# A two-layer graph block on 16 graphs: degrees turned by an identity product, a reciprocal row kept in eight copies, a new order of the steps, halves for the first and the last graph

## What was changed

The adjacency load and the mask come in two halves with a semaphore each, and `mask_done` counts halves. `sum_degrees` takes 128 neighbouring columns as weights where it took every fourth. For graphs from 2 on the clamped 128 x 4 degrees are turned by one product with the identity to 4 x 128 in the same PSUM bank, inverted there, written to DRAM as a row in eight copies, and each copy is read by sixteen partitions. PE begins with 28 transposes of the identity. The first graph's h0 is normalised, rounded and aggregated in halves; the last graph's second layer runs in halves of 256 columns, the second half in the first layer's PSUM banks, and its rest is done by VectorE instead of GpSimd. The order of instructions is new on every engine, the DMA queue included.

```diff
+            def raise_clock():
+                pe.wait_ge(constants_set, 1)
+                for i in range(28):
+                    nc.tensor.transpose(deg_ps[:, i % K * P:(i % K + 1) * P], ident[:], ident[:])
+
+            def aggregate_first_hi(half):
...
+                for k in range(half * K // 2, (half + 1) * K // 2):
+                    nc.tensor.matmul(agg_ps[0][:], h0_hi[0][:, k, :], mask[0][:, k, :], start=(k == 0), stop=False)
...
             def sum_degrees(b):
-                wait(pe, deg_done, b)
+                wait(pe, rdeg_done, b)
...
-                        mm = nc.tensor.matmul(deg_ps[:, c:c + 1], halves[:, k, c, :, 1], ones[:],
+                        mm = nc.tensor.matmul(deg_ps[:, c:c + 1], halves[:, k, c * P:(c + 1) * P, 1], ones[:],
...
+            def transpose_degree(b):
+                pe.wait_ge(deg_done, b + 1)
+                nc.tensor.transpose(deg_ps[0:K, P:2 * P], deg[b % TWO][:], ident[:]).then_inc(deg_transposed, 1)
...
             def invert_degree(b):
...
+                    dve.wait_ge(deg_transposed, b - PROMPT + 1)
+                    wait(dve, rdeg_saved[b % TWO], 16 * transfers(b - TWO, TWO))
+                    nc.vector.reciprocal(rdegT[b % TWO][:], deg_ps[0:K, P:2 * P]).then_inc(rdeg_done, 1)
...
             def save_rdeg(b):
                 sp.wait_ge(rdeg_done, b + 1)
-                sp.dma_start(rdeg_all[b].rearrange("(q c) -> q c", c=K), rdeg[b % TWO][:]
+                sp.dma_start(rdeg_all[b].rearrange("r (c q) -> c r q", q=P),
+                             rdegT[b % TWO][:].rearrange("c (a q) -> c a q", a=1).to_broadcast([K, COPIES, P])
                              ).then_inc(rdeg_saved[b % TWO], 16)
...
-                sp.dma_start(rdeg_row[b % MASKS][:], rdeg_all[b:b + 1, :].to_broadcast([P, N])
+                sp.dma_start(rdeg_row[b % MASKS][:],
+                             rdeg_all[b].rearrange("r (a n) -> r a n", a=1).to_broadcast([COPIES, P // COPIES, N])
...
             def step(s):                       # TensorE, s = 4 to 13
+                sum_degrees(s)
+                transpose_h0(s)
+                aggregate_lo(0, s - 1, h0_lo, h0_lo_done)
+                root_hi(1, s - 3, minus_h1T_hi, h1T_hi_done)
+                transpose_degree(s)
+                transpose_h2(s - 4)
+                transpose_h1(s - 2)
+                root_lo(1, s - 3, minus_h1T_lo, h1T_lo_done)
+                root_hi(0, s - 1, h0T_hi, h0T_hi_done)
+                rel_hi(1, s - 3)
+                aggregate_hi(1, s - 2, minus_h1_hi, h1_hi_done)
+                rel_lo(1, s - 3)
+                rel_hi(0, s - 1)
+                root_lo(0, s - 1, h0T_lo, h0T_lo_done)
+                aggregate_lo(1, s - 2, minus_h1_lo, h1_lo_done)
+                rel_lo(0, s - 1)
+                aggregate_hi(0, s, h0_hi, h0_hi_done)
...
+            transpose_h1(15)                   # TensorE's last instructions
+            rel_hi(1, 14)
+            rel_lo(1, 14)
+            aggregate_hi(1, LAST, minus_h1_hi, h1_hi_done, 0)
+            aggregate_lo(1, LAST, minus_h1_lo, h1_lo_done, 0)
+            aggregate_hi(1, LAST, minus_h1_hi, h1_hi_done, 1)
+            aggregate_lo(1, LAST, minus_h1_lo, h1_lo_done, 1)
+            root_hi(1, LAST, minus_h1T_hi, h1T_hi_done, 0)
+            root_hi(1, LAST, minus_h1T_hi, h1T_hi_done, 1)
+            root_lo(1, LAST, minus_h1T_lo, h1T_lo_done, 0)
+            rel_hi(1, LAST, 0)
+            root_lo(1, LAST, minus_h1T_lo, h1T_lo_done, 1)
+            rel_lo(1, LAST, 0)
+            rel_hi(1, LAST, 1)
+            transpose_h2(14)
+            rel_lo(1, LAST, 1)
+            transpose_h2(LAST, 0)
+            transpose_h2(LAST, 1)
...
+            def rest_last_n(half):             # VectorE
+                dve.wait_ge(n_hi_done[1], upto(LAST, half))
...
+                nc.vector.tensor_tensor(nT_lo[1][LAST % TWO][:, c], nT[1][LAST % TWO][:, c],
+                                        nT_hi[1][LAST % TWO][:, c].bitcast(F32), ALU.subtract).then_inc(n_lo_done[1], 1)
```

More of the change, by code:

```diff
@@ L100, in graph_block_kernel @@
         x_loaded = [sem(f"x_loaded{i}") for i in range(BATCHES)]
-        adj_loaded = [sem(f"adj_loaded{i}") for i in range(ADJ)]
+        adj_loaded = [[sem(f"adj_loaded{i}_{half}") for half in range(2)] for i in range(ADJ)]
         out_stored = [sem(f"out_stored{i}") for i in range(TWO)]
@@ L198, in step @@
[L198 to L203, removed]
+                load_adj(s, 1)
+                save_rdeg(s - 1)
+                load_adj(s + 2, 0)
+                load_x(s + 3)
+                spread_rdeg(s - 1)
+                store(s - 6)
             load_x(0)
-            load_adj(0)
+            load_adj(0, 0)
+            load_adj(0, 1)
@@ L207, in _ @@
             load_x(1)
             load_weights(0)
-            load_adj(1)
+            load_adj(1, 0)
+            load_adj(1, 1)
+            load_x(2)
+            load_adj(2, 0)
+            load_adj(2, 1)
             load_weights(1)
-            load_x(2)
             load_x(3)
-            load_adj(2)
+            load_adj(3, 0)
             load_x(4)
+            load_adj(4, 0)
             load_x(5)
-            for s in range(BATCHES + 4):
-                step(s)
+            load_adj(3, 1)
@@ new lines, in _ @@
+            save_rdeg(2)
+            load_adj(5, 0)
+            load_x(6)
+            spread_rdeg(2)
+            load_adj(4, 1)
+            save_rdeg(3)
+            load_adj(6, 0)
+            load_x(7)
+            spread_rdeg(3)
+            load_adj(5, 1)
+            save_rdeg(4)
+            load_adj(7, 0)
+            load_x(8)
+            spread_rdeg(4)
+            load_adj(6, 1)
+            store(0)
+            save_rdeg(5)
+            load_adj(8, 0)
+            load_x(9)
+            spread_rdeg(5)
@@ new lines, in _ @@
+            for s in range(7, 11):
+                step(s)
+            load_x(14)
+            load_adj(11, 1)
+            save_rdeg(10)
+            load_x(15)
+            load_adj(13, 0)
+            spread_rdeg(10)
+            store(5)
+            load_adj(12, 1)
+            load_adj(14, 0)
+            save_rdeg(11)
+            spread_rdeg(11)
+            store(6)
+            load_adj(13, 1)
+            load_adj(14, 1)
+            save_rdeg(12)
+            load_adj(15, 0)
+            spread_rdeg(12)
@@ L218, in _ @@
+            store(7)
+            save_rdeg(13)
+            load_adj(15, 1)
+            spread_rdeg(13)
+            store(8)
+            store(9)
+            save_rdeg(14)
+            spread_rdeg(14)
+            save_rdeg(15)
+            store(10)
+            spread_rdeg(15)
+            store(11)
+            store(12)
+            store(13)
+            store(14)
+            store(LAST, 0)
+            store(LAST, 1)
             for i in range(TWO):
-                sp.wait_ge(out_stored[i], 16 * BATCHES // TWO)
+                sp.wait_ge(out_stored[i], 16 * (BATCHES // TWO + (i == LAST % TWO)))
@@ L233, in aggregate_hi @@
+            def aggregate_hi(layer, b, h_hi, h_hi_done, half=None):
+                bank = agg_ps[0] if half == 1 else agg_ps[layer]
+                if half == 1:
+                    pe.wait_ge(n_done[0], b + 1)
+                else:
+                    wait(pe, n_done[layer], b)
                 pe.wait_ge(h_hi_done, b + 1)
-                pe.wait_ge(mask_done, b + 1)
+                pe.wait_ge(mask_done, 2 * (b + 1))
+                c = columns(half)
                 for k in range(K):
-                    nc.tensor.matmul(agg_ps[layer][:], h_hi[b % TWO][:, k, :], mask[b % MASKS][:, k, :],
+                    nc.tensor.matmul(bank[:, c], h_hi[b % TWO][:, k, :], mask[b % MASKS][:, k, c],
@@ L237, in aggregate_hi, with aggregate_lo @@
                                      start=(k == 0), stop=False)
-            def aggregate_lo(layer, b, h_lo, h_lo_done):
+            def aggregate_lo(layer, b, h_lo, h_lo_done, half=None):
+                bank = agg_ps[0] if half == 1 else agg_ps[layer]
                 pe.wait_ge(h_lo_done, b + 1)
+                c = columns(half)
                 for k in range(K):
-                    mm = nc.tensor.matmul(agg_ps[layer][:], h_lo[b % TWO][:, k, :], mask[b % MASKS][:, k, :],
+                    mm = nc.tensor.matmul(bank[:, c], h_lo[b % TWO][:, k, :], mask[b % MASKS][:, k, c],
@@ L257, in root_hi @@
-            def root_hi(layer, b, hT_hi, hT_hi_done):
+            def root_hi(layer, b, hT_hi, hT_hi_done, half=None):
                 if b == 0:
@@ L261, in root_hi @@
                         pe.wait_ge(bias_done, 2)
[L262 to L272, removed]
+                bank = v_ps[0] if half == 1 else v_ps[layer]
@@ new lines, in root_hi, with root_lo @@
+                if half == 1:
+                    pe.wait_ge(h_done[0], b + 1)
+                else:
+                    wait(pe, h_done[layer], b)
+                pe.wait_ge(hT_hi_done, b + 1)
+                c = columns(half)
```

(219 more changed lines are left out.)

358 lines of the change are left out of this document (201 added, 157 removed).

## What the kernel has to compute

```python
# x: (16, 512, 128) f32, adj: (16, 512, 512) int32 of zeros and ones
h = maximum(layernorm(x), 0)
masks = [adj == 1 and adj != 1,   # relation 0: always empty
         adj == 1]                # relation 1
deg = maximum(masks.sum(axis=2), 1)

def conv(x, w_rel, w_root, b):
    out = einsum('bnd,de->bne', x, w_root) + b
    for r in range(2):
        agg = einsum('bij,bid->bjd', masks[r], x) / deg[r]
        out = out + einsum('bjd,de->bje', agg, w_rel[r])
    return out

h = elu(conv(h, w_rel1, w_root1, b1))
h = elu(conv(h, w_rel2, w_root2, b2))
return x + h
```

## Where the time went without the edit

| what | value |
|---|---|
| median of three runs | 167.23 us |
| the profiled execution's own time | 168.52 us |
| its span in the profile | 166.7 us |
| PE busy / weight loads | 148.7 us (89%) / 120.9 us (73%) |
| ScalarE / GpSimd / VectorE busy | 122.5 / 116.9 / 115.6 us |
| share of PE in the chain that ended last | 75% |
| PE's longest wait (for the first mask, until 8.8 us) | 8.8 us |
| divide by degree, VectorE 128x512, mean | 688 ns |
| round the quotient, ScalarE 128x512, mean | 630 ns |
| its rest, GpSimd 128x512, mean | 1417 ns |
| exp, then clip, ScalarE 128x512, mean | 686 and 634 ns |
| minus elu, VectorE 128x512, mean | 751 ns |
| store of one result, median from issue to landing | 2.6 us |

### One profiled run, no edit

The page is one execution under the profiler, slowest core; times in us unless marked ns, Lnnn a source line. Parts: engine busy times, 40 slices in busy tenths (PEclk is TensorE's granted clock), DMA queues, the critical chain, the costliest instruction groups (busy, mean ns, idle before and its releaser), DMA issues.

```text
span 166.7 us, 3144 instructions
## 1 busy us (share of the span) xinstructions
PE 148.7 (89%) x908; PEld 120.9 (73%) x908; DVE 115.6 (69%) x307; ACT 122.5 (73%) x230; POOL 116.9 (70%) x141
## 2 busy tenths in 40 slices
PE   0089989999999999899999999999999999998931
PEld 0087867878888868688888888888887879875610
DVE  1366849969678779587877778797978675655631
ACT  3346968798878879587978788797978784876530
POOL 2371996997979777696979797979797937465320
PEclk9999999999999999999999999999999999999985
DMA  4999992949877487959596979564866060402222
GB/s 162 290 339 351 351 349 51 310 68 238 181 178 255 110 273 107 324 114 272 151 244 191 188 238 191 176 187 155 148 237 125 1 128 1 109 23 63 63 63 63
DMA packets 30513, 29.46 MB, mean 177 GB/s; under 512 B 3360, under 2 KB 20512, under 8 KB 30496
## 3 DMA queue, kind: packets, MB, share of 16 engines
q1 hardware_dynamic: 30496, 29.26, 64.1%
HBM read 25.04 MB, written 4.22 MB: 176 GB/s over the span
## 4 chain that ended last, share of the span: by engine, by line
PE 75%; DMA 11%; issue 4%; DVE 3%; POOL 3%; ACT 2%; POOLq 1%; SPq 0%; DVEq 0%; ACTq 0%
PE agg_ps_l L236 16%; PE agg_ps_l L242 15%; PE v_ps_l L249 15%; PE deg_ps L284 9%; PE v_ps_l L254 8%; PE h0T_ps L300 4%; DMA adj_in<-in_adj_dram 4%; PE minus_h_ps L314 4%; DMA rdeg_all<-rdeg 3%; PE minus_h_ps L307 3%; DMA rdeg_row<-rdeg_all 3%; POOL minus_h1T_lo L698 2%; POOL nT_lo_l L704 1%; PE deg_ps L291 1%; ACT expT_l L437 1%
## 5 line engine op out<-in xcount | busy, mean ns | idle before, releaser
L704 POOL TENSOR_TENSOR nT_lo_l<-nT_l,nT_hi_l 128x512 fp32r<-128x512 f32 x32 | 45.4, 1417 | 27.8 <-ACT nT_hi_l L428 26.7
L406 ACT ACTIVATE h<-x_all,shift,rstd 128x128 f32<-128x128 f32 x64 | 26.3, 484 | 5.4 <-POOL shift L686 5.4
L527 DVE TENSOR_TENSOR nT_l<-agg_ps_l,rdeg_row 128x512 f32<-128x512 f32 x32 | 22.0, 688 | 11.1 <-DMA rdeg_row<-rdeg_all 8.8
L437 ACT ACTIVATE expT_l<-v_ps_l,bias 128x512 f32<-128x512 f32 x32 | 22.0, 686 | 7.9 <-PE v_ps_l L254 7.7
L428 ACT ACTIVATE nT_hi_l<-nT_l 128x512 fp32r<-128x512 f32 x32 | 20.2, 630 | 8.5 <-DVE nT_l L527 8.4
L284 PEld LDWEIGHTS deg_ps<-ones,mask 128*128 128x128 bf16 x256 | 16.8, 167 | 12.9 <-DVE mask L540 9.4
L284 PE MATMUL deg_ps<-ones,mask 128*128 128x1 bf16 x256 | 18.1, 200 | 8.8 <-DVE mask L540 8.8
L540 DVE TENSOR_SCALAR mask<-adj_in 128x1024 fp32r<-128x1024 int32 x32 | 23.0, 725 | 2.7 <-DMA adj_in<-in_adj_dram 2.6
L569 DVE SCALAR_TENSOR_TENSOR minus_h2T<-v_ps_l,bias,expT_l 128x512 f32<-128x512 f32 x16 | 12.0, 751 | 17.3 <-ACT expT_l L443 17.3
L692 POOL TENSOR_TENSOR h_lo<-h,h_hi 128x512 fp32r<-128x512 f32 x16 | 20.7, 1291 | 2.4 <-ACT h_hi L413 2.4
L698 POOL TENSOR_TENSOR minus_h1T_lo<-minus_h1T,minus_h1T_hi 128x512 fp32r<-128x512 f32 x16 | 20.7, 1296 | 2.0 <-ACT minus_h1T_hi L423 1.4
(11 more groups left out here) (60 smaller groups left out, 284.5 us busy)
## 6 DMA issues: line engine op xcount, KB each, us to landing
adj_in<-in_adj_dram SPq DMA_DIRECT2D x16, 1024.0 KB, 7.6
x_all<-in_x_dram SPq DMA_DIRECT2D x16, 256.0 KB, 7.7
out_dram<-out_sb SPq DMA_DIRECT2D x16, 256.0 KB, 2.6
rdeg_row<-rdeg_all SPq DMA_DIRECT2D x14, 256.0 KB, 5.0
weights<-in_L_gnn_w_rel_dram SPq DMA_DIRECT2D x2, 128.0 KB, 6.5
rdeg_all<-rdeg SPq DMA_DIRECT2D x14, 2.0 KB, 4.3
weights<-in_L_gnn_w_root_dram SPq DMA_DIRECT2D x2, 64.0 KB, 6.2
bias_in<-in_L_gnn_b_dram SPq DMA_DIRECT2D x2, 0.5 KB, 5.9
```

The lines of the kernel that those rows point to most:

```text
L406: a = nc.scalar.activation(h0[b % TWO][:, k, :], x_block(b, k), ACT.Relu, bias=shift[b % TWO][:, k:k + 1], scale=rstd[b % TWO][:, k:k + 1])
L437: nc.scalar.activation(expT[layer][:], v_ps[layer][:], ACT.Exp, bias=bias[:, layer:layer + 1], scale=(1.0, -1.0)[layer]).then_inc(exp_done ...
L527: nc.vector.tensor_tensor(nT[layer][b % TWO][:], agg_ps[layer][:], rdeg_row[b % MASKS][:], ALU.mult).then_inc(n_done[layer], 1)
L704: nc.gpsimd.tensor_tensor(nT_lo[layer][b % TWO][:], nT[layer][b % TWO][:], nT_hi[layer][b % TWO][:].bitcast(F32), ALU.subtract).then_inc(n ...
```

## On the chip

The kernel now needs 4.9% less time.

The changed kernel takes 159.23 us (158.91 to 159.59, 4 runs) against 167.75 us of the kernel before (166.89 to 169.69, 4 runs). The ratio is 0.951, 95% interval 0.945 to 0.957. The prediction was 163.2 us, with a range of 159.8 to 166.0 and 0.82 for faster: the direction held, the gain of 8.5 us is twice the expected one, and the time lies just under the range. Medians here are of all runs; ratios leave out runs over 1.5% above the fastest of the same kernel, so a ratio need not be that of the medians.

The account below looks back on a forecast made before the run. TensorE was taken to bound the kernel from 20 us to 148.5 us. The terms 1.6 - 1 - 2 - 0.6 - 2 + 0.5 = -3.5 us, and a little more, gave 163.2 us, range 159.8 to 166.0.

Parts of the forecast that it names:

- a little more: Degree products: a further gain, with no number, if neighbouring columns load faster as weights.
- way to the other side: TensorE waits each step for VectorE's clamp and inversion: 0.5 us in 12 steps, 6 us, time 169.5; slower by over 1%: 0.07.
- 14 turns of 0.11 us: Middle: one turn of the degrees added to TensorE's work in each of 14 graphs, 1.6 us more.
- idle time won back: Middle: the new order wins back 1 us of the 1.9 us that TensorE idles between 20 and 80 us.
- The row's trip through DRAM is hidden: Middle: TensorE is the bound, so the new way of the degrees is worth little by itself.
- The forecast's rival: Every step: TensorE, without slack, waits for VectorE's clamp and again its inversion, 0.5 us in each of 12 steps, 6 us.
- 2 us from the early products: Start: 28 early products, run while TensorE waits for the first mask, remove the half pace's cost of about 2 us.
- 0.6 from the mask in halves: Start: the first mask in halves ends earlier by about one half's pass, 0.6 us.
- the half pace: Start: TensorE runs slowly, four transposes 0.96 us against 0.44 later, four aggregations 1.71 against 0.94; costs about 2 us.
- 8.2 us instead of 10.2: End, after the last aggregation: halves shorten most passes and the 1.4 us rest leaves GpSimd, 2 us less.
- 0.5 us lost again: End: about 0.5 us of the gain goes because less TensorE work is left to cover the last graph's first layer.

## Looking back

### Why the forecast had the direction right and the size wrong

**The main cause.** The kernel before summed the degrees with every fourth column of the mask as weights, 16 loads a graph whose elements lie 16 bytes apart; the change takes neighbouring columns, 4 bytes apart. A load fell from 168 to 97 ns, and a graph's 16 products from about 1.00 to 0.43 us, on the engine that was the limit. Putting every fourth column back into the changed kernel, and nothing else, took it from 159.23 to 166.50 us: 7.3 of the 8.5 us gained. A graph's step went from 8.39 to 8.97 us with it. The Trainium skill, "SBUF — State Buffer", section "Specifications (TRN2)", gives SBUF lines of 16 bytes and asks for at least two accesses to a line for full bandwidth. One element a line before and four a line after, with 168 and 97 ns a load, fit that; only these two distances were run, so the line as the reason is not shown.

**The step that failed.** The forecast had TensorE as the limit, which the windows before and after bear out (59.95 of 60 us busy after). It then counted TensorE's own work and named the weight loads last, as "a little more", with no number in the sum. (The sum of -3.5 us gives 163.2 when it is taken from the span of 166.7 us; taken from the time of 167.23 it gives 163.7, so at most 0.5 us stood for the loads. The 169.5 us of its way to the other side fit neither, and 14 turns of 0.11 us are 1.5 us, not 1.6.) That term was the largest of all: 0.57 us a graph. Less the 0.11 us of the new turn this is 0.46 us, and the distance between two graphs' degree products went from 8.85 to 8.39 us, as much. Over 13 steps it is 6.0 us, where the forecast's middle stood at 0.6 us slower (1.6 for the turns less 1 for idle time won back; these two were about right, with 1.1 us of idle time won back between 20 and 80 us). The price of the loads could be read before, though no row of before has neighbouring columns: a group of 16 products of a single column took 1.0 us where four products of 512 columns take 0.94, so the loads, not the columns, set its length.

**"The row's trip through DRAM is hidden" held only for the slow products.** The shorter products put into the old kernel by themselves gave 166.81 us, 0.5 to 2.4% less than the 168.21 us of the kernel before beside it. There VectorE waited 11.6 us for the row and TensorE 4.4 us for VectorE; without the trip the same kernel took 161.70 us. In the kernel before VectorE had waited 8.8 us already, but TensorE behind it 1.2 us only. So the old order had little more slack than the trip needed, and the 0.57 us used it up. The forecast's rival was of this kind (TensorE waiting for VectorE's degree work in every step), but it gave the danger to the new order, where it does not occur, and not to the old one.

**The gain counts in the new order, with the turned degrees in it.** The turned degrees in the old order cost as much as they save (170.76 us, ratio 1.004): the row is in time, but the inversion of 4 x 128 takes 0.94 us against 0.18 for 128 x 4, and it stands ahead of the divide that TensorE needs. The new order leaves 6.7 us between TensorE's last products into the aggregate's bank and its return to it, where the old one has 4.4 with TensorE's wait in it, and 3.9 in the kernel without the trip, where TensorE did not wait. Moving only the row's read ahead of the store in the queue did not help (ratio 0.982 to the kernel before, against 0.985 with neighbouring columns alone): the untransposed write took 4.3 us to land. The new order with the old, untransposed trip was not run, so how much of the rest belongs to the turn and how much to the order stays open.

**The eight copies do nothing for the time.** With one copy the changed kernel took 158.08 us against 159.23; VectorE waits for the row in neither, and in the traces most of the difference is there before the third graph's degree products.

**The start gave 0.2 us in the profile, not 2.6.** The forecast took two gains there: 2 us from the early products and 0.6 from the mask in halves. The first graph's aggregation does end 3 us earlier, at 12.0 us. But the second graph's mask waits for its transfer, with the DMA engines busy throughout, so TensorE idles from 12.0 to 13.7 us. Then its granted clock is 0.56 and 0.50, the 1.2 GHz level, from 15 to 18.3 us, where it was 1.00 in the same stretch of the kernel before. The third graph's degree products begin at 18.34 us against 18.56 before. Without the early products they begin at 18.24, and that kernel took 159.64 us (159.53 to 161.01), the same within its scatter: the half pace then falls on the first graph and not on the second. The step that failed here is that removing the half pace brings the steady steps forward; the transfer of the second mask took the gain. In another execution with the same start (the kernel with the last graph whole) that mask came sooner, TensorE idled 0.46 us, its clock stayed at 1.00, and the products began at 16.64 us. So what the start gives varies by more than 1.5 us between executions, and the mask in halves was not tried alone.

**The end was under-sized a little.** From the last aggregation to the end of the span the forecast had 8.2 us instead of 10.2, less 0.5 us lost again, and the trace shows 7.6. With the last graph whole again this stretch was 10.4 us, so the halves and the move of the rest from GpSimd to VectorE, the two together, are what shortens it. The 0.5 us are not seen: from the last graph's degree products to the last aggregation's end it is 21.6 us with the halves and without. The time of the kernel without them, 160.49 us, gives them 1.3 us only. In the execution traced the last graph's degree products began 2.4 us earlier, by the early start told above, and that hides most of the 2.8 us more behind them; whether its other executions began early too is not known.

**The sum.** By the two traces the spans differ by 9.2 us: 0.2 up to the third graph's degree products, 6.4 from there to the end of the last aggregation (13 steps of 0.46 make 6.0 of them), and 2.6 after it. The forecast had 2.6, then 0.6 the other way, then 1.5. Its direction came out right by the two ends of the kernel, while most of the gain lies in the middle, where it had a loss; and the 2.4 us too much at the start hid part of that miss. So the direction was luck in good part.

### What to carry to other kernels

Where the limit is TensorE and some of its products have few columns, price the weight loads first, by the distance between the elements that they read: here four neighbours in 16 bytes instead of one made 16 products 0.57 us shorter. An engine made faster eats the slack that hid others' latencies, so a saving has to be tried in the new order and in the old; here shorter products were worth 7.3 us in the new order and about 2.5 (1.5% by the ratio) in the old. Count an early start only up to the next transfer that isn't there yet.

### What the runs showed of the hardware beyond expectation

A VectorE inversion went with the elements of a partition, and dearly, in the two shapes that ran: 4 x 128 took 941 ns, and 128 x 4 took 0.18 us, where a 128 x 512 product of two tensors took 660 to 690 ns. Turning the degrees made the write a few large pieces, but it cost VectorE 0.76 us a graph.

The granted clock of the profile does not tell everything: in the kernel before, four transposes took 0.96 us in a stretch for which 1.00 is shown (8.8 to 12 us), and 0.44 us later on at the same 1.00. And in the changed kernel TensorE's two early pauses of 1.85 us (for the first mask) and 1.7 us (for the second) came before the fall to 0.50, while pauses of 0.7 and 0.5 us in the same places, in the kernel with the last graph whole, were followed by no fall.
